# Fifteen of the weight loads issued by ScalarE instead of SyncE

## The chip, the cores and the metric

The kernel runs on all 8 cores of one Trainium2 chip. Each core computes two of the sixteen batches and reads all the weights for itself; the cores do not talk to each other. The metric is the device time of one execution in microseconds, that of the slowest core. The trace is of core 3.

## The reference

The model is one block of three residual layers on `x` of 16 batches by 64 tokens by 1024 features, all in float32:

```
x = x + xattn(layernorm(x), ctx)      # q = xn Wq^T; k, v = ctx Wkv^T; 16 heads of 64, causal; out Wout^T
x = x + attn(layernorm(x))            # q, k, v = xn W + b; 16 heads of 64, no mask; out Wo + bo
x = x + ffn(layernorm(x))             # gelu(xn16 W0^T + b0) -> float16, W1^T + b1 -> float16
```

The causal mask of the first layer reaches only the first 64 context rows, so only these are read. The first-layer query projection, the 256-wide context, the two attentions and a feed-forward layer of 4096 are multiplied with about 61 MB of float32 weights, of which each core reads all, for its 128 tokens.

## The kernel before

**Weight tiles.** The weights are laid out by the host as a stream of 58 tiles, each 128 partitions by 4 blocks by 512 columns of float32, 1 MB. Tiles 0 to 9 belong to the cross-attention (keys 0, queries 1 to 4, values 5, output 6 to 9), 10 to 21 to query, key and value of the self-attention, 22 to 25 to its output projection, 26 to 41 to the up projection and 42 to 57 to the down projection. All engines go through the stream in this order.

**What happens to one tile.** A tile lands in one of `RAW` = 10 slots of `raw` (tile t in slot t mod 10). ScalarE rounds it to float32r (`w_hi`, line 336, `round_tile`), VectorE subtracts the rounded tile from the raw one (`w_lo`, line 507, `lower_piece`), and TensorE multiplies with both halves (line 690, `accumulate`). `w_hi` and `w_lo` have `SPLIT` = 5 slots each. Seven tiles (the set `NATIVE`: 0, 1, 2, 5, 6, 7 and 35) are multiplied from `raw` in float32 with no rounding. Tiles 55, 56 and 57 are moved and worked on in 2, 4 and 4 pieces.

**Loads.** All loads are issued by SyncE in the order of the stream, by `load` in its block (lines 248 to 260), on one DMA queue. Tile t may be issued once its slot is free: when VectorE has made the low half of tile t-10 (semaphore `ready`), or TensorE has multiplied with it, where t-10 is in `NATIVE` (semaphore `used`). SyncE does nothing else between the first loads and the stores of the result.

**Order on ScalarE.** ScalarE's program is written out by hand: `round_to(n)` rounds all tiles up to n that are not rounded yet, and between such calls stand the copies out of PSUM (`take_flat`, `take_T`, `take_values`, `take_probs`, `norm_hi`, `take_hidden`), the exponentials and the GELUs. Around the layer norm between the first and the second layer it reads:

```
            round_to(self_tile(0, 1))       # up to tile 14
            for h in range(HALVES):
                norm_hi(1, h)               # xT_hi, which the first product of the self-attention reads
            round_to(self_tile(0, 1) + 1)   # tile 15
            take_flat(self_tile(0, 0) + 1, self_acc(0, 0), self_t(0, 0))
```

On VectorE the same place reads `norm(1, ...)`, then `lower_to(S_Q + 1)`, which makes the low half of tile 11, then the two `norm_lo(1, h)`. On TensorE, `keep_clock()` runs 13 products on the identity while the norm is made, then the transposes `norm_T(1, h)`, and then `self_part(0, 0, 0, normed=1)`, which waits for `norm_hi`. In the feed-forward layer, ScalarE alternates the rounding of one tile with a GELU or a `take_hidden`.

Of the kernel before, what the change touches and what calls it, by code (L numbers as in the profile page):

```python
# [52 lines left out]
C_O = C_V + 1  # L53
# [8 lines left out]
TILES = DOWN + DOWN_TILES  # L62


NATIVE = {C_K, C_Q, C_Q + 1, C_V, C_O, C_O + 1, UP + 9}
SPLIT_TILES = [t for t in range(TILES) if t not in NATIVE]

IDLE_PRODUCTS = 13
RAW = 10
SPLIT = 5  # L70


# [44 lines left out]
def pieces(t):  # L117

    return BLOCKS if t >= TILES - 2 else 2 if t == TILES - 3 else 1


def transfers(t):

    return pieces(t) if t >= TILES - 3 else 1


def pieces_before(t):
    return sum(pieces(n) for n in SPLIT_TILES if n < t)


def split_use(t):

    return SPLIT_TILES.index(t)


def build(nc, x, ctxT, weights, biases, out):
    with ExitStack() as stack:
        def sb(name, shape, dt=F32):
            return stack.enter_context(nc.sbuf_tensor(name, shape, dt))
# [4 lines left out]
        def sem(name):  # L144
            return stack.enter_context(nc.semaphore(name))


        raw = sb("raw", [P, RAW, BLOCKS, COLS])
        w_hi = sb("w_hi", [P, SPLIT, BLOCKS, COLS], F32R)
        w_lo = sb("w_lo", [P, SPLIT, BLOCKS, COLS], F32R)  # L150

# [51 lines left out]
        x_landed, ctx_landed, bias_landed = sem("x_landed"), sem("ctx_landed"), sem("bias_landed")  # L203
        landed = [sem(f"landed{s}") for s in range(RAW)]
        piece_landed = {(t, n): sem(f"piece_landed{t}_{n}") for t in range(TILES) if transfers(t) > 1 for n in range(pieces(t))}
        hi_done, ready = sem("hi_done"), sem("ready")
# [32 lines left out]
        def piece(t, n):  # L239
            size = BLOCKS // pieces(t)  # L240
            return slice(n * size, (n + 1) * size)
# [4 lines left out]
        @block.sync  # L246
        def _(sp):
            def load(t):
                if t - RAW in NATIVE:

                    sp.wait_ge(used, t - RAW + 1)
                elif t >= RAW:

                    sp.wait_ge(ready, pieces_before(t - RAW + 1))
                if transfers(t) > 1:
                    for n in range(pieces(t)):
                        part = piece(t, n)
                        sp.dma_start(raw[:, t % RAW, part], weights[t, :, part]).then_inc(piece_landed[t, n], 16)
                else:
                    sp.dma_start(raw[:, t % RAW], weights[t]).then_inc(landed[t % RAW], 16)  # L260

            sp.dma_start(res[:], x).then_inc(x_landed, 16)
            sp.dma_start(ctx_T[:], ctxT).then_inc(ctx_landed, 16)
            load(C_K)
            sp.wait_ge(raw_cleared, 1)
            sp.dma_start(bias_raw[0:2 * BIAS_ROWS], biases).then_inc(bias_landed, 16)
            for t in range(C_Q, TILES):
                load(t)
            for n, cols in enumerate(OUT_PARTS):

                sp.wait_ge(res_done, n + 1)
                sp.dma_start(out[:, cols], res[:, cols]).then_inc(stored, 16)
            sp.wait_ge(stored, 16 * len(OUT_PARTS))
# [40 lines left out]
        def _(act):  # L314
            rounded = 0

            def round_to(last):

                nonlocal rounded
                for t in range(rounded, min(last + 1, TILES)):  # L320
                    if t not in NATIVE:
                        round_tile(t)
                rounded = max(rounded, last + 1)

            def round_tile(t):
                if transfers(t) == 1:
                    act.wait_ge(landed[t % RAW], 16 * (t // RAW + 1))
                slot = split_use(t) % SPLIT
                if split_use(t) >= SPLIT:

                    act.wait_ge(used, SPLIT_TILES[split_use(t) - SPLIT] + 1)
                for n in range(pieces(t)):
                    part = piece(t, n)
                    if transfers(t) > 1:
                        act.wait_ge(piece_landed[t, n], 16)
                    nc.scalar.activation(w_hi[:, slot, part], raw[:, t % RAW, part], ACT.Copy).then_inc(hi_done, 1)  # L336

            def norm_hi(n, h):

                use = T_NORM[n] + h  # L340
                act.wait_ge(t_full, use + 1)
                if n == 0:

                    nc.scalar.activation(xT[:, half_blocks(h)].rearrange("p k t -> p (k t)"), bank_t[use % 2][:], ACT.Copy)
                if n < 2:
                    nc.scalar.activation(xT_hi[:, half_blocks(h)].rearrange("p k t -> p (k t)"), bank_t[use % 2][:],
                                         ACT.Copy).then_inc(norm_hi_done, 1)
                else:
                    nc.scalar.activation(xT_hi[:, half_blocks(h)].rearrange("p k t -> p (k t)"), t_f16(use),
                                         ACT.Copy).then_inc(t_taken[use % 2], 1)  # L350
# [43 lines left out]
            take_flat(C_K, A_CK, T_CK, first=True)  # L394
            take_flat(C_K, A_CK + 1, T_CK + 1)
            round_to(C_Q + 2)
            for h in range(HALVES):
                take_T(kT[:, half_blocks(h)], T_CK + h)
            take_flat(C_Q + 1, A_CQ, T_CQ[0])
            round_to(C_Q + 3)  # L400

            act.wait_ge(bias_ready, 1)
# [7 lines left out]
            exp(1)  # L410
            take_values(C_V, A_CV + 1, 1)
            round_to(C_O + 3)
            take_probs(1)
            round_to(S_Q)
# [47 lines left out]

            round_to(UP + SPLIT)
            for g in range(UPS):
# [559 lines left out]
```

## Time and profile before

| | us |
|---|---|
| median of the runs | 199.4 (198.43 to 210.12) |
| the profiled execution's own time | 197.32 |
| its span, first to last instruction, slowest core | 195.6 |
| TensorE busy | 173.8 |
| VectorE busy | 150.8 |
| ScalarE busy | 130.0 |
| the weights' queue, share of 16 DMA engines' time | 94.9% |

The spans of the eight cores lie between 193.6 and 195.6 us, all at a granted clock of 1.00 (one at 0.999). A busy share is a mean over stages with different limits; the views of single stretches say which engine or transfer ends last there. Times in the rows count from the start of the span.

### The profile page before, as it was taken

The numbers are of one execution on the slowest core, as the hardware profiler recorded it, in microseconds if no ns is written. First come the engines' busy times: TensorE is split into PE (matmuls) and PEld (weight loads), VectorE is DVE, ScalarE is ACT, GpSimd is POOL, SyncE is SP. The second block draws the span as 40 slices with busy tenths as digits, with TensorE's granted clock in tenths as the row PEclk, the third lists the DMA queues.
The fourth block names the chain that finished last, engine by engine and source line by source line (L and its number), as shares of the span: only waits on it lengthen the run. The fifth ranks groups of instructions, "written<-read, shape, count | busy, mean of one in ns | idle before, by whom it ended". The sixth has DMA issues, their size and how long they took to land.

```text
span 195.6 us, 2485 instructions; the slowest of 8 cores (193.6 to 195.6 us)
## 1 busy us (share of the span) xinstructions
PE 173.8 (89%) x990; PEld 126.3 (65%) x990; DVE 150.8 (77%) x124; ACT 130.0 (66%) x120; POOL 7.9 (4%) x18
## 2 busy tenths in 40 slices
PE   0389999999999999999999999999999997566991
PEld 0334476655877887877778877776677765444640
DVE  1470457589589997798998789999899867686793
ACT  2222653499663779587388678989899774748391
POOL 3630000000010000000000010000000000000000
PEclk9999999999999999999999999999999999999999
DMA  6899999999999999999999999999999999999923
GB/s 184 258 325 328 337 367 323 357 325 347 354 345 333 347 355 333 345 343 332 320 318 322 343 350 328 343 337 352 342 345 335 338 355 337 357 309 276 274 96 107
DMA packets 10117, 62.22 MB, mean 318 GB/s; under 512 B 1129, under 2 KB 1513, under 8 KB 3067
## 3 DMA queue, kind: packets, MB, share of 16 engines
q1 hardware_dynamic: 10107, 62.08, 94.9%
q8 instruction: 8, 0.13, 0.3%
q14 instruction: 2, 0.02, 0.0%
HBM read 61.55 MB, written 0.52 MB: 317 GB/s over the span
## 4 chain that ended last, share of the span: by engine, by line
PE 34%; issue 30%; DMA 18%; DVE 11%; ACT 4%; SPq 0%; POOLq 0%; POOL 0%; DVEq 0%
PE accs L690 26%; DMA raw<-in_weights 18%; DVE w_lo L507 8%; PE bank_s L690 5%; ACT w_hi L336 3%; PE bank_t L792 1%; DVE stats L526 1%; DVE res L524 1%; PE accs L815 1%; PE accs L709 1%; DVE halfs L534 1%; PE bank_t L956 0%; PE bank_s L780 0%; PE bank_t L764 0%; ACT flat L358 0%
## 5 line engine op out<-in xcount | busy, mean ns | idle before, releaser
L507 DVE TENSOR_TENSOR w_lo<-raw,w_hi 128x2048 fp32r<-128x2048 f32 (+2 forms) x58 | 116.1, 2031 | 20.6 <-ACT w_hi L336 20.5
L336 ACT ACTIVATE w_hi<-raw 128x2048 fp32r<-128x2048 f32 (+2 forms) x58 | 98.8, 1710 | 24.4 <-DMA raw<-in_weights 17.6
L690 PE MATMUL accs<-w_hi,xT_hi 128*128 128x512 f32 x116 | 46.8, 403 | 0.6 <-DVE w_lo L507 0.6
L690 PE MATMUL accs<-w_lo,xT_hi 128*128 128x512 f32 x116 | 45.3, 391 | 0.0
L690 PE MATMUL bank_s<-w_hi,acts 128*128 128x512 f32 x64 | 26.7, 417 | 7.2 <-DVE w_lo L507 7.1
L690 PE MATMUL accs<-w_hi,acts 128*128 128x512 f32 x104 | 31.0, 397 | 0.0
L690 PEld LDWEIGHTS accs<-w_hi,xT_hi 128*128 128x128 f32 x116 | 21.8, 188 | 6.5 <-issue 1.7
L690 PE MATMUL bank_s<-w_lo,acts 128*128 128x512 f32 x64 | 25.0, 391 | 0.0
L690 PEld LDWEIGHTS accs<-w_lo,xT_hi 128*128 128x128 f32 x116 | 21.8, 188 | 4.2
L690 PEld LDWEIGHTS accs<-w_hi,acts 128*128 128x128 f32 x104 | 19.4, 188 | 4.5 <-issue 0.2
L690 PEld LDWEIGHTS bank_s<-w_hi,acts 128*128 128x128 f32 x64 | 12.0, 187 | 15.2 <-DVE w_lo L507 7.8
L690 PE MATMUL accs<-raw,xT 128*128 128x512 f32 x32 | 14.7, 596 | 0.0
L690 PEld LDWEIGHTS bank_s<-w_lo,acts 128*128 128x128 f32 x64 | 12.0, 188 | 1.9
L690 PE MATMUL accs<-raw,ctx_T 128*128 128x512 f32 x16 | 9.6, 744 | 1.4 <-DMA raw<-in_weights 1.4
L358 ACT ACTIVATE flat<-accs 128x512 f32<-128x512 f32 x8 | 4.8, 597 | 8.3 <-PE accs L690 8.3
L690 PEld LDWEIGHTS accs<-raw,xT 128*128 128x128 f32 x32 | 5.8, 190 | 6.3 <-issue 6.2
L730 PE MATMUL bank_t<-ident,turned 128*128 128x128 f32 x16 | 3.1, 353 | 7.7 <-DVE turned L534 7.7
L690 PE MATMUL accs<-w_lo,acts 128*128 128x512 f32 x24 | 9.4, 390 | 0.0
L730 PEld LDWEIGHTS bank_t<-ident,turned 128*128 128x128 f32 x16 | 2.4, 182 | 7.9 <-issue 7.3
L526 DVE BATCH_NORM_STATS2 stats<-res 128x6 f32<-128x512 f32 x6 | 4.1, 692 | 4.4 <-DMA res<-in_x 4.3
L690 PEld LDWEIGHTS accs<-raw,ctx_T 128*128 128x128 f32 x16 | 3.7, 241 | 5.6 <-issue 5.4
L709 PE MATMUL accs<-bias_parts,pick 128*128 128x512 f32 x16 | 6.9, 443 | 0.0
(73 smaller groups left out, 134.2 us busy)
## 6 DMA issues: line engine op xcount, KB each, us to landing
raw<-in_weights SPq DMA_DIRECT2D x55, 1024.0 KB, 18.3
raw<-in_weights SPq DMA_DIRECT2D x8, 256.0 KB, 22.1
raw<-in_weights SPq DMA_DIRECT2D x2, 512.0 KB, 25.9
res<-in_x SPq DMA_DIRECT2D x1, 512.0 KB, 3.5
out<-res SPq DMA_DIRECT2D x1, 256.0 KB, 2.4
out<-res SPq DMA_DIRECT2D x2, 128.0 KB, 2.3
ctx_T<-in_ctxT SPq DMA_DIRECT2D x1, 128.0 KB, 3.3
late<-in_biases SPq DMA_DIRECT2D x1, 72.0 KB
```

The costliest lines, as they stand in the source:

```text
L336: nc.scalar.activation(w_hi[:, slot, part], raw[:, t % RAW, part], ACT.Copy).then_inc(hi_done, 1)
L358: nc.scalar.activation(flat[use % 2][:], acc[a % ACCS], ACT.Copy).then_inc(acc_taken[a % ACCS], 1)
L507: nc.vector.tensor_tensor(w_lo[:, slot, part], raw[:, t % RAW, part], w_hi[:, slot, part].bitcast(F32), ALU.subtract).then_inc(ready, 1)
L524: nc.vector.tensor_tensor(res[:, cols], res[:, cols], acc[bank], ALU.add).then_inc(acc_taken[bank], 1)
L526: last = nc.vector.bn_stats(stats[:, h, :], res[:, cols])
L534: nc.vector.tensor_scalar(dst[:, cols], res[:, cols], mv[:, 0:1], rstd[:], ALU.subtract, ALU.mult).then_inc(xn_done, 1)
L690: last = nc.tensor.matmul(bank, tokens, w, start=start and n == 0, stop=stop and n == len(passes) - 1)
L709: nc.tensor.matmul(bank, pick[:, row], bias_parts[:, half_cols(h)], start=True, stop=False)
L730: last = nc.tensor.transpose(bank_t[use % 2][:, here], xn[:, cols], ident[:])
L792: last = nc.tensor.transpose(bank_t[use % 2][:, i * P:(i + 1) * P], two, ident[:])
L815: last = nc.tensor.matmul(into[b][head, cols], v[own, dims], turned[own, g, own], start=True, stop=True)
```

## The change

SyncE skips the loads of the tiles in `BY_SCALAR`: every second tile from 21 to 51 but tile 45, whose slot is freed by TensorE: fifteen tiles (21, 23, ..., 43, 47, 49, 51). ScalarE issues each of them on its own DMA queue, inside `round_to`, right behind the rounding of the tile eight places ahead in the stream. It first waits for the same thing that SyncE waited for, the low half of tile t-10. For tile 43 the place eight ahead is tile 35, which is not rounded, so the load stands behind the rounding of tile 34 and the `take_hidden` that follows it.

```
+AHEAD = 8
+BY_SCALAR = [t for t in range(C_O + 15, TILES - 6, 2) if t - RAW not in NATIVE]
...
             def load(t):                                   # SyncE
+                if t in BY_SCALAR:
+                    return
                 if t - RAW in NATIVE:
...
                 for t in range(rounded, min(last + 1, TILES)):   # ScalarE, round_to
                     if t not in NATIVE:
                         round_tile(t)
+                    if t + AHEAD in BY_SCALAR:
+                        load(t + AHEAD)
...
+            def load(t):                                   # ScalarE
+
+                act.wait_ge(ready, pieces_before(t - RAW + 1))
+                nc.scalar.dma_start(raw[:, t % RAW], weights[t]).then_inc(landed[t % RAW], 16)
```

## Rows read from the trace of the kernel before

**Rows 1.** The page: its head, section 1, and the DMA lines of section 2

```profile
span 195.6 us, 2485 instructions; the slowest of 8 cores (193.6 to 195.6 us)
...
DMA  6899999999999999999999999999999999999923
GB/s 184 258 325 328 337 367 323 357 325 347 354 345 333 347 355 333 345 343 332 320 318 322 343 350 328 343 337 352 342 345 335 338 355 337 357 309 276 274 96 107
```

**Rows 2.** Busy time by stretch: us and instructions of each engine, clock, DMA share

```profile
core 3: us, PE busy (x) PEld busy (x) DVE busy (x) ACT busy (x) POOL busy (x), PEclk, DMA share, GB/s
57.00:109.00 52.00, 51.75 (x355) 41.59 (x354) 47.31 (x35) 35.76 (x32) 0.00 (x0) 1.00 1.00 335
110.00:150.00 40.00, 39.69 (x204) 30.54 (x203) 37.98 (x24) 35.81 (x33) 0.55 (x1) 1.00 1.01 343
...
170.00:180.00 10.00, 6.45 (x25) 4.45 (x26) 7.12 (x5) 6.55 (x5) 0.00 (x0) 1.00 1.00 310
```

**Rows 3.** Waits in the stretch 150 to 180: us, times, longest

```profile
ACT w_hi L336 <- DMA raw<-in_weights: 9.5, 10, 1.8
```

**Rows 4.** Timeline of ScalarE, 138 to 180: roundings of tiles 44, 45, 49, 54

```profile
147.81 1.95 ACT L336 ACTIVATE w_hi<-raw 128x2048 fp32r<-128x2048 f32 x1
...
150.44 1.92 ACT L336 ACTIVATE w_hi<-raw 128x2048 fp32r<-128x2048 f32 x1 [0.19 <-DMA raw<-in_weights]
...
162.59 1.92 ACT L336 ACTIVATE w_hi<-raw 128x2048 fp32r<-128x2048 f32 x1 [1.37 <-DMA raw<-in_weights]
...
178.01 2.86 ACT L336 ACTIVATE w_hi<-raw 128x2048 fp32r<-128x2048 f32 x2 [0.57 <-DMA raw<-in_weights]
```

**Rows 5.** Timeline of ScalarE, 48 to 66: tiles 13, 14, norm_hi, tile 15

```profile
50.94 1.92 ACT L336 ACTIVATE w_hi<-raw 128x2048 fp32r<-128x2048 f32 x1 [0.80 <-DMA raw<-in_weights]
54.01 1.91 ACT L336 ACTIVATE w_hi<-raw 128x2048 fp32r<-128x2048 f32 x1 [1.15 <-DMA raw<-in_weights]
57.17 1.09 ACT L346 ACTIVATE xT_hi<-bank_t 128x512 fp32r<-128x512 f32 x2 [1.25 <-PE bank_t L730]
61.03 1.92 ACT L336 ACTIVATE w_hi<-raw 128x2048 fp32r<-128x2048 f32 x1 [2.77 <-PE accs L690]
```

**Rows 6.** Timeline of VectorE, 48 to 66: low half of 11, norm_lo, 12 to 14

```profile
56.80 2.29 DVE L507 TENSOR_TENSOR w_lo<-raw,w_hi 128x2048 fp32r<-128x2048 f32 x1
59.00 1.28 DVE L540 TENSOR_TENSOR acts<-bank_t,xT_hi 128x512 fp32r<-128x512 f32 x2
60.20 6.69 DVE L507 TENSOR_TENSOR w_lo<-raw,w_hi 128x2048 fp32r<-128x2048 f32 x3
```

**Rows 7.** Timeline of SyncE's issues, 59 to 60 and 117 to 118: tiles 21, 38

```profile
59.11 0.33 SPq L260 DMA_DIRECT2D raw<-in_weights  x1
...
117.46 0.33 SPq L260 DMA_DIRECT2D raw<-in_weights  x1
```

**Rows 8.** Timeline of TensorE, 50 to 66: transposes, first bias product, first weight product

```profile
56.48 1.11 PE L730 MATMUL bank_t<-ident,turned 128*128 128x128 f32 x8 [0.33 <-DVE turned L534]
57.35 0.47 PE L709 MATMUL accs<-bias_parts,pick 128*128 128x512 f32 x1
57.83 0.50 PE L690 MATMUL accs<-w_hi,xT_hi 128*128 128x512 f32 x1
```

**Rows 9.** Timeline of TensorE, 10 to 22: first and second group of eight products

```profile
10.68 5.74 PE L690 MATMUL accs<-raw,ctx_T 128*128 128x512 f32 x8 [1.36 <-DMA raw<-in_weights]
16.26 3.60 PE L690 MATMUL accs<-raw,xT 128*128 128x512 f32 x8
```

**Rows 10.** Timeline of VectorE, 113 to 190: tiles 28 to 37; 54 and 55; 56 and 57

```profile
115.14 20.10 DVE L507 TENSOR_TENSOR w_lo<-raw,w_hi 128x2048 fp32r<-128x2048 f32 x9
...
179.95 4.56 DVE L507 TENSOR_TENSOR w_lo<-raw,w_hi 128x2048 fp32r<-128x2048 f32 x3 [0.19 <-ACT w_hi L336]
185.59 5.19 DVE L507 TENSOR_TENSOR w_lo<-raw,w_hi 128x512 fp32r<-128x512 f32 x8 [1.07 <-ACT w_hi L336]
```

**Rows 11.** The page, sections 3 and 6: queues; issues and their time to landing

```profile
q1 hardware_dynamic: 10107, 62.08, 94.9%
q8 instruction: 8, 0.13, 0.3%
...
raw<-in_weights SPq DMA_DIRECT2D x55, 1024.0 KB, 18.3
...
out<-res SPq DMA_DIRECT2D x2, 128.0 KB, 2.3
```

**Rows 12.** Timeline of ScalarE in the up projection, 120 to 129

```profile
120.42 1.91 ACT L336 ACTIVATE w_hi<-raw 128x2048 fp32r<-128x2048 f32 x1
122.22 0.59 ACT L460 ACTIVATE acts<-bank_t 128x512 fp32r<-128x512 f16 x1
122.70 1.92 ACT L336 ACTIVATE w_hi<-raw 128x2048 fp32r<-128x2048 f32 x1
...
128.23 0.60 ACT L470 ACTIVATE halfs<-accs 128x512 f16<-128x512 f32 x1 [0.84 <-PE accs L690]
```

**Rows 13.** All waits of core 3: TensorE's weight loads that waited on issue

```profile
PEld accs L690 <- issue: 15.3, 48, 1.7
...
PEld bank_s L690 <- issue: 5.4, 5, 1.7
```

## The prediction, made before the change was run

> **What bounds the kernel now.** I read the page first: the DMA line stands at 9 or more in tenths from the third slice to the third from last, at 309 to 367 GB/s and only in the last two of these at 275 [rows 1]. The busy time by stretch says it sharper: the DMA share is 1.00 in all three stretches shown, while TensorE is 99.5% busy from 57 to 109 and 65% from 170 to 180 [rows 2]. So the transfers never stop, but who ends last changes. From 57 to 109 it is TensorE (51.75 of 52.00 us). In the up projection, VectorE and ScalarE go in step: nine low halves in 20.10 us, 2.23 each [rows 10], and ScalarE rounds a tile every 2.28 us with a copy or a GELU between [rows 12]. From tile 45 on it is the stream: its rounding at 150.44 waits for the landing, and in the next 30 us ten roundings do, 9.5 us in all [rows 3, 4]. Tile 44 had not waited. Landings come every (178.01 - 150.44) / 9 = 3.06 us there, every (150.44 - 54.01) / 31 = 3.11 from tile 14 on [rows 4, 5]. Consumption needs 2.23 to 2.28, so a delay made in the middle is paid back at about 0.8 us a tile in the tail. The sum is therefore about three things: where a delay arises, whether the stream ever runs dry, and in which order tiles land.
>
> **SyncE's side.** Fifteen issues of 0.33 us [rows 7] leave SyncE. They were on nobody's path: the median load took 18.3 us from issue to landing [rows 11], so five or six tiles stood queued. Gain: 0. SyncE's later loads no longer stand behind the skipped ones; each still waits for its own slot, so it goes out at most as early as one tile's work, 2 to 3 us, into a queue that is full. Cover: the backlog; if that is gone, this is worth those 2 to 3 us.
>
> **ScalarE's load of tile 21: a new wait on the path.** It stands behind the rounding of tile 13, which ends at 50.94 + 1.92 = 52.9 [rows 5], and waits for the low half of tile 11, which ends at 56.80 + 2.29 = 59.1 [rows 6], exactly when SyncE issued it, 59.11 [rows 7]. ScalarE stands 6.2 us. Queued behind it: the rounding of tile 14 (was 54.01), then the two norm_hi (were 57.17). New times: issue 59.1 + 0.33, rounding of 14 to 61.4, first norm_hi at 61.4 instead of 57.2, so **4.2 us late**. TensorE needs it at once: the transposes end at 57.6 and the first weight product stood at 57.83 [rows 8]. VectorE's norm_lo, then tile 12, move by about 3 us. As TensorE is full until 109, nothing in the middle gives the 4.2 back.
>
> **TensorE's clock after that gap.** It would idle from 57.8 to 62.0, with keep_clock already over. The granted clock in all stretches is 1.00, the 2.4 GHz level [rows 2], and no row shows such a gap within the kernel. Bounds: 0, or what the start shows, where the first eight products took 5.74 us and the next eight 3.60 [rows 9], so 2.1. Part of the first was a wait for landings; I take 0 and keep 2.1.
>
> **The other fourteen loads.** Tile 23's waits for the low half of tile 13, the second of three that take from 60.20 to 66.9, so until 64.7, 1.7 us behind the rounding of 15 [rows 5, 6], and stands ahead of a take_flat whose transposes TensorE comes to only after the next tile: hidden. 25 to 41, 47, 49 and 51 wait for a low half that is ready when the rounding eight behind ends: nothing but the issue, 0.33 each [rows 7] if ScalarE stands for it, 0 if it overlaps the running activation. In the middle ScalarE is busy 35.8 of 52 us [rows 2], so that is hidden. In the up projection it is full [rows 12]: six loads, 2.0 us, plus 0.5 for tile 43's, which has a rounding less before it: the low half of 33 is the sixth of the nine from 115.14, so ends at 128.5, and the GELU behind the load had started at 128.23 [rows 10, 12]. Total delay at tile 44: 4.2 + 2.0 + 0.5 = 6.7 us (between 4.2 and 8.8): its rounding at 154.5 instead of 147.81.
>
> **Does the stream run dry?** The tightest place is the second norm. Tile 38 was issued at 117.46 [rows 7]; tile 37 landed at 150.44 - 8 x 3.11 = 125.6. A transfer needs some 2.3 us beyond its data (that of 128 KB took 2.3, [rows 11]). Margin: 125.6 - 117.5 - 2.3 = **5.8 us**, against 4.2 of delay. It holds, narrowly. Dry cost: 0.
>
> **The order of landing: the term that decides.** Before, one queue kept the stream's order. Now odd tiles are on a queue of their own. Bounds: both queues served by time of issue, then tile 46 lands as before, about 150.44 + 3.1 = 153.5; or the odd queue gets its share at once, then 47, 49 and 51 overtake it: they are issued right behind the roundings of 39, 41 and 43, of which the last ends at about 154.5 and each other one 2 x 2.28 + 0.33 = 4.9 earlier, so at 144.7, 149.6 and 154.5. In that case tiles 0 to 46, 47, 49 and 51 are the first fifty, and 46 lands when the fiftieth, tile 49, landed before: 162.6 [rows 4]. I take this end. The row nearest to it: the small instruction queue moved its 8 packets in the same time as the loads' queue of 10107 [rows 11], and no weight load of TensorE waited longer than 1.7 us on issue [rows 13]; behind an 18 us backlog they would have. The Trainium skill's "DMA: Bandwidth & Descriptors", section "Queues, rings and completion order", states that each DMA engine takes turns between the queues that have work, packet by packet; by that rule tile 46 lands at 162.6 and the sum is 200.8, by service in order of issue 199.4.
>
> In the middle the same overtaking makes even tiles late, but there the 4.2 us stall has moved the need for them as well, and five slots of rounded tiles stand between. Cost: 0; without that cover up to four tiles' landings, 12 us, as four odd tiles can be ahead.
>
> **The sum.** Without the overtaking: tile 44's low half at 158.8, tile 46's two of 2.23 later, 163.2; seven more, then 4.56 and 5.19 [rows 10]: 188.6, before the 190.8 at which VectorE ended before. The 6.7 us are paid back in full. With it: 162.6, rounding 1.92, eight low halves of 2.23 = 17.8 (46 to 53), 4.56 (54, 55), 5.19 (56, 57): 192.1 against 185.59 + 5.19 = 190.8. **+1.4 us.** What follows (last products, output) is unchanged. The span goes to 197.0 and the profiled execution's own time from 197.32 to 198.7. That execution was 2.1 us under the median of the runs, 199.4; on the median's scale it is 199.4 + 1.4 = **200.8 us**.
>
> **Rivals.**
> - *Nothing happens* (0.14). The queues are served by time of issue, the change doesn't reorder anything, and the tail absorbs the stall: 199.4. For it: issue times hardly move. Against: rows 11 and 13.
> - *The second queue moves more bytes* (0.10). For it: single slices reach 367 GB/s against 343 in the middle of the stream [rows 1, 2]; if all did from 59 to 189, 130 x (1 - 343 / 367) = 8.5 us go, half of it gives 195. Against: the DMA share is already 1.00 [rows 2], there is no gap for a queue to fill. The skill's same page, section "Issuing engines are not separate DMA queues", says that loads issued from several engines run on the same 16 and save the issuing time alone; by it this case is empty.
> - *The stream runs dry at the second norm* (0.20), the one on the slow side. Place: between the landing of 37 and 38. Price: every us of delay above the 5.8 of margin goes one to one into the end. The stall gives 4.2, the slow clock up to 2.1, nine loads between 57 and 117 up to 0.33 each if they all stand on the path: 9.3. Then 3.5 us dry and 200.8 + 3.5 = 204.3. It decides from 5.8, and passes 2% (203.4) from 8.4.
> - *Two interleaved queues move less* (0.10). The rate of the stretch from 57 to 109, 335 GB/s, is already 8 under the next one, and 310 occurs [rows 2]. At 328, 5% less, over 130 us: +6, 206 to 207. Against: nothing but that packets and engines stay the same.
>
> **Chances.** Forecast 0.46, rivals 0.14, 0.10, 0.20, 0.10. A difference under 2% (4.0 us) can hardly be told from no change here. Faster by over 2%: most of the second rival, 0.08. Slower: over half of the third (0.12) and all of the fourth, 0.22. Within 2%: 0.70. The range reaches to 196.0 (most of the second rival) and to 206.0 (all of the third); what is left out is some 0.06 below and 0.08 above. The forecast's own range is 199 to 202.5.
>
> **What would show it.** The first norm_hi at 61.4, with ScalarE's idle time ahead of tile 14 up to 59.4: the stall. TensorE at 1.00 behind it: the clock. Odd tiles' issue to landing near 7 us, even tiles' longer than before: the overtaking. Roundings of even tiles in the tail that wait some 4 us, odd ones that don't wait. DMA share 1.00 between 115 and 130: not dry. VectorE's last low half near 192. The forecast is wrong if norm_hi stays at 57, if landings keep the stream's order, or if the 345 GB/s of the tail move by more than 2%.

## The result, and the profile after

The changed kernel took 200.43 us in the median (200.21 to 200.53, 4 runs), the kernel before 198.92 in the same comparison. The ratio is **1.0131, with a 95% interval of 1.009 to 1.0172**: 2.6 us slower (1.8 to 3.4). The medians lie closer: the 198.92 has a 210.12 in it, and without that it is 198.43, 2.0 us below. The profiled execution took 200.21 us, with a span of 198.5 on core 2; before it was 197.32 and 195.6. (Executions in which the cores of a die ran at a granted clock near 0.87 took some per cent longer and are part of no ratio here: the 210.12, all of the first four experiments, seven of eight of the fifth, and a few single ones.)

The page of the changed kernel: its head, two lines of section 2, the two load queues of section 3 and two lines of section 6.

```profile
span 198.5 us, 2485 instructions; the slowest of 8 cores (196.9 to 198.5 us)
...
PEclk9999999999996699999999999999999999699999
DMA  6899999999999999999999999599999999998923
GB/s 167 263 325 335 358 347 329 355 334 350 348 348 343 340 335 343 355 348 294 307 332 315 357 327 327 188 304 310 350 327 345 355 322 352 358 344 273 325 99 106
...
q1 hardware_dynamic: 7947, 46.35, 69.1%
q10 hardware_dynamic: 2160, 15.73, 24.1%
...
raw<-in_weights SPq DMA_DIRECT2D x40, 1024.0 KB, 19.2
raw<-in_weights ACTq DMA_DIRECT2D x15, 1024.0 KB, 11.6
```

Three things are new against [rows 1]. The granted clock falls in slices 13 and 14 (60 to 69 us) and once in the tail. The DMA line, 9 without a break before, has a 5, with 188 GB/s, in slice 26 (124 to 129 us). And the loads of ScalarE's queue land 11.6 us after their issue in the median, those of SyncE's 19.2.

**The stall.** Timeline of ScalarE in the changed kernel, 48 to 72 us, then that of TensorE, 56 to 72 us (start, duration; L342 is the rounding, L347 the new issue, L357 norm_hi):

```profile
51.55 1.92 ACT L342 ACTIVATE w_hi<-raw 128x2048 fp32r<-128x2048 f32 x1 [0.48 <-PE accs L701]
60.04 0.37 ACTq L347 DMA_DIRECT2D raw<-in_weights  x1
60.51 1.91 ACT L342 ACTIVATE w_hi<-raw 128x2048 fp32r<-128x2048 f32 x1 [7.04 <-DVE w_lo L518]
62.33 1.07 ACT L357 ACTIVATE xT_hi<-bank_t 128x512 fp32r<-128x512 f32 x2
```

```profile
58.27 0.47 PE L720 MATMUL accs<-bias_parts,pick 128*128 128x512 f32 x1
62.96 0.79 PE L701 MATMUL accs<-w_hi,xT_hi 128*128 128x512 f32 x1 [4.21 <-ACT xT_hi L357]
63.55 0.63 PE L701 MATMUL accs<-w_lo,xT_hi 128*128 128x512 f32 x1
...
68.06 0.39 PE L701 MATMUL accs<-w_hi,xT_hi 128*128 128x512 f32 x1
```

The engines ran 0.9 us later here than in the execution before, from the first eight products on, which took 6.54 us instead of the 5.74 of [rows 9]. With that taken out, norm_hi starts at 61.4 (57.17 in [rows 5]). TensorE waits 4.21 us, and then works through tile 10 at 0.63 us a product instead of 0.39 (one starts every 0.43 us instead of every 0.23, which is the 1.2 GHz level instead of 2.4): 62.96 to 68.06 is 5.1 us for what took 2.9 before. So 4.2 us of stall and 2.2 us of slow clock: the low half of tile 28 ends at 124.7, 7.3 us later than before, of which 0.9 is the late start.

**The dry stream.** Busy time by stretch of the changed kernel (same columns as [rows 2]), and the DMA view of 124 to 126.5 us:

```profile
57.00:68.00 11.00, 6.46 (x22) 4.98 (x22) 8.07 (x7) 2.88 (x3) 0.00 (x0) 0.69 1.00 348
...
118.00:128.00 10.00, 9.69 (x61) 8.12 (x60) 9.20 (x11) 7.33 (x9) 0.55 (x1) 1.00 0.77 252
128.00:160.00 32.00, 32.00 (x154) 23.95 (x152) 30.54 (x14) 29.75 (x26) 0.00 (x0) 1.00 0.99 332
```

```profile
DMA packets 29, 0.15 MB, mean 59 GB/s; under 512 B 12, under 2 KB 12, under 8 KB 12
...
raw<-in_weights SPq DMA_DIRECT2D x1, 1024.0 KB, 6.5
```

The DMA share of 118 to 128 is 0.77, and from 124 to 126.5 only 0.15 MB moved: the data of the stream up to tile 37 was in (36 landed at 125.0, 37 at 125.9). Tile 38, issued at 124.8, took 6.5 us on an empty queue, so it landed at 131.2, 5.4 us behind tile 37 instead of 3.1. That is 2.3 us of transfer time.

Not all cores of this execution were so dry. Core 3, the same stretches, and its last low halves:

```profile
57.00:68.00 11.00, 6.79 (x26) 5.33 (x25) 8.07 (x6) 4.39 (x4) 0.00 (x0) 0.84 1.01 346
118.00:128.00 10.00, 9.69 (x60) 7.80 (x59) 9.27 (x9) 8.14 (x9) 0.55 (x1) 1.00 0.93 320
...
170.55 22.59 DVE L518 TENSOR_TENSOR w_lo<-raw,w_hi 128x2048 fp32r<-128x2048 f32 x17 [1.32 <-ACT w_hi L342]
```

It has the same stall of 4.21 us, but only seven slow products behind it. Tile 38 landed 3.0 us behind 37, and tile 46 at 162.7, the forecast's number. Still VectorE ended at 193.1 and the span is 198.1, 2.5 us longer than that of core 3 before. Over the eight cores, VectorE ended at 193.7 to 194.0 on the three driest (DMA share 0.72 to 0.77) and at 192.4 to 193.1 on the other five (0.86 to 0.93); before, at 189.2 to 191.0. So the dry stream is worth some 1 us at the end, an estimate from one execution, and most of the loss is there without it.

**The overtaking.** The DMA view of 60 to 64 us, right behind the issue of tile 21, and that of 76 to 90 us (queue: packets, MB, share of 16 engines):

```profile
q1 hardware_dynamic: 184, 1.36, 97.7%
q10 hardware_dynamic: 1, 0.01, 0.9%
```

```profile
q10 hardware_dynamic: 326, 2.41, 51.1%
q1 hardware_dynamic: 329, 2.42, 47.8%
```

Once packets of both are under way they share evenly. But the load of tile 21, issued at 60.04 on its empty queue, had its first full packets at 64.0, some 4 us later, while the other queue went on alone. Timeline of ScalarE, 156 to 182 us, and of VectorE, 160 to 194:

```profile
158.38 1.92 ACT L342 ACTIVATE w_hi<-raw 128x2048 fp32r<-128x2048 f32 x1 [0.84 <-DMA raw<-in_weights]
...
164.68 1.92 ACT L342 ACTIVATE w_hi<-raw 128x2048 fp32r<-128x2048 f32 x1 [3.90 <-DMA raw<-in_weights]
...
166.98 1.90 ACT L342 ACTIVATE w_hi<-raw 128x2048 fp32r<-128x2048 f32 x1
169.20 11.05 ACT L342 ACTIVATE w_hi<-raw 128x2048 fp32r<-128x2048 f32 x6 [0.33 <-DMA raw<-in_weights]
```

```profile
166.63 27.11 DVE L518 TENSOR_TENSOR w_lo<-raw,w_hi 128x2048 fp32r<-128x2048 f32 x19 [4.00 <-ACT w_hi L342]
```

Tile 46 is rounded at 164.68, the moment it lands, after ScalarE has waited 3.90 us for it; tile 47, which had overtaken it, follows at once. From there VectorE makes nineteen low halves in 27.11 us without a gap and ends at 193.74, where before it ended at 190.8 with gaps in between [rows 10]. That 3.0 us is the difference of the spans, 2.9.

### The profile page after: what moved, and what is told of

Its sections match the earlier page's. It is cut to its first block, busy times and chain, and to the rows that moved or that the text cites. A ratio compares the mean times of both kernels' runs of the same rounds, so it can differ in the third digit from the quotient of the medians.

```text
span 198.5 us, 2485 instructions; the slowest of 8 cores (196.9 to 198.5 us)
## 1 busy us (share of the span) xinstructions
PE 176.0 (89%) x990; PEld 130.1 (66%) x990; DVE 150.1 (76%) x124; ACT 129.4 (65%) x120; POOL 7.9 (4%) x18
## 4 chain that ended last, share of the span: by engine, by line
PE 33%; issue 33%; DMA 14%; DVE 14%; ACT 3%; SPq 1%; POOLq 0%; POOL 0%; DVEq 0%
PE accs L701 26%; DMA raw<-in_weights 14%; DVE w_lo L518 11%; PE bank_s L701 4%; ACT w_hi L342 2%; PE bank_t L803 1%; DVE stats L537 1%; DVE res L535 1%; PE accs L826 1%; PE accs L720 1%; DVE halfs L545 1%; PE bank_t L967 0%; PE bank_s L791 0%; PE bank_t L775 0%; ACT v L376 0%
## 5 line engine op out<-in xcount | busy, mean ns | idle before, releaser
L342 ACT ACTIVATE w_hi<-raw 128x2048 fp32r<-128x2048 f32 (+2 forms) x58 | 98.3, 1707 | 27.0 <-DMA raw<-in_weights 10.5
L701 PE MATMUL accs<-w_hi,xT_hi 128*128 128x512 f32 x116 | 47.8, 412 | 5.0 <-ACT xT_hi L357 4.2
L701 PE MATMUL accs<-w_lo,xT_hi 128*128 128x512 f32 x116 | 46.3, 399 | 0.0
L701 PE MATMUL accs<-w_hi,acts 128*128 128x512 f32 x104 | 31.6, 403 | 0.0
L701 PE MATMUL bank_s<-w_lo,acts 128*128 128x512 f32 x64 | 26.0, 406 | 0.0
L701 PEld LDWEIGHTS accs<-w_lo,xT_hi 128*128 128x128 f32 x116 | 22.4, 193 | 4.3
L701 PEld LDWEIGHTS accs<-w_hi,acts 128*128 128x128 f32 x104 | 20.0, 193 | 4.6 <-issue 0.2
L701 PEld LDWEIGHTS bank_s<-w_lo,acts 128*128 128x128 f32 x64 | 12.6, 197 | 2.5
L701 PE MATMUL accs<-raw,ctx_T 128*128 128x512 f32 x16 | 10.4, 799 | 1.1 <-DMA raw<-in_weights 1.1
## 6 DMA issues: line engine op xcount, KB each, us to landing
raw<-in_weights SPq DMA_DIRECT2D x40, 1024.0 KB, 19.2
raw<-in_weights ACTq DMA_DIRECT2D x15, 1024.0 KB, 11.6
```

Source lines behind the costliest of these rows:

```text
L701: last = nc.tensor.matmul(bank, tokens, w, start=start and n == 0, stop=stop and n == len(passes) - 1)
```

## The experiments

For the first four there is no ratio. They are told together, and only landings are read from them.

**Tile 21 back to SyncE; tile 21 alone; the tail's three alone; the stall filled with work.** Edits to the changed kernel:

```
e1: -range(C_O + 15, TILES - 6, 2)   +range(C_O + 17, TILES - 6, 2)
e2: +BY_SCALAR = [21]
e3: +BY_SCALAR = [47, 49, 51]
e4: behind the two norm_T(1, h):  +keep_clock(17)
```

> The changed kernel with the load of tile 21 given back to SyncE, the other fourteen as in the change. Theory (three terms: ScalarE's wait for the low half of tile 11 delays TensorE by 4.2 us; its clock falls in that gap, 2.1 us more; the sum, 6.4 us, passes the margin of the stream at tile 38, which stands dry for about 2 us; and in the tail the odd tiles overtake tile 46): the first norm_hi is back at 57 to 58, the granted clock is 1.00 from 57 to 68, tile 38 lands 3 us after 37, VectorE's last low half is near 192: ratio to the kernel before 1.007 (1.004 to 1.010). Rival (the second queue in itself costs, by its rate or by ScalarE's issues): still 1.013, with the DMA rate of 68 to 114 below that of before. Rival (the stall is everything): 1.000.

> Only the load of tile 21 is ScalarE's, all others are SyncE's. Theory: the stall of 4.2 us, the clock's 2.1 and a dry stream at tile 38 of about 2 us, and no overtaking in the tail; the roundings of the last tiles wait for landings in order. The stream ends 2 us later, ratio 1.010 (1.005 to 1.014). Rival (only the overtaking costs, delays of the middle are paid back): 1.000. Rival (second queue in itself): 1.000.

> Only tiles 47, 49 and 51 are ScalarE's. Theory: nothing happens up to tile 45; then 47 and 49 land ahead of 46, which lands some 6 to 9 us later than before, VectorE is then full to the end: last low half near 192 instead of 190.8, ratio 1.006 (1.003 to 1.009). Rival (landings keep the order of issue, or VectorE pays it back): 1.000.

> The changed kernel with 17 more products on the identity behind the transposes norm_T(1, h), 4.0 us of work in the gap in which TensorE waits for norm_hi. Theory: the granted clock stays at 1.00, tile 10 is multiplied in 2.9 us instead of 5.1, the delay at tile 28 is 4.2 instead of 6.4 us, below the margin of 5.8, so tile 38 lands 3 us after 37. What is left is the overtaking: ratio 1.007 (1.004 to 1.010). Rival (the clock's 2.1 us are hidden, and the end is set by the overtaking alone): 1.013 as the change.

Medians: 203.2, 210.2, 203.8 and 207.6 us beside 204.6 of the kernel before: two below it and two above. Nothing on the sizes is taken from them. The order of landing can be read: with three tiles on the second queue, tile 46 landed at 162.4 to 163.8 on cores 4 to 7. Three of the edits are repeated below on another chip. The fourth, the whole change with the stall filled, is not; below, only tile 21's part of it is filled.

**Tile 21 alone** (e2's kernel).

> Only the load of tile 21 is ScalarE's, on another chip than the first time. There (granted clock 0.87 on one die) it was 210.2 against 204.6 of the kernel before. Theory for a chip at full clock: the stall of 4.2 us and the clock's 2.1, a stream dry for about 2 us behind tile 37, landings in order after it, the last tiles waiting for them: ratio 1.010 (1.005 to 1.015). Rival (delays of the middle are paid back in the tail): 1.000. Rival (TensorE is short of time to the end, as in the first run): 1.020 and more.

One execution counts, the profiled one: 200.4 us against a median of 197.7 before, 1.014, without an interval. Busy time by stretch:

```profile
57.00:68.00 11.00, 6.59 (x22) 5.13 (x23) 8.06 (x7) 2.88 (x3) 0.00 (x0) 0.69 1.02 351
118.00:128.00 10.00, 9.69 (x61) 8.09 (x60) 9.20 (x11) 7.33 (x9) 0.55 (x1) 1.00 0.70 233
```

One load in the wrong place makes the stall, the clock of 0.69 and the dry stream (0.70). The same execution holds a comparison: on cores 0 and 6 the clock of that stretch was 0.84 and the DMA share 0.95, and their spans are 195.6 and 195.1 us, where the other six have 196.2 to 198.5. Tile 38 landed 6.4 us behind 37; tile 21 had overtaken 19 and 20, all others landed in order, and the last roundings waited for landings as before, only later: on the slowest core the stream ended at 192.7 instead of 189.4.

**Tiles 47, 49 and 51 alone** (e3's kernel).

> Only tiles 47, 49 and 51 are ScalarE's, on another chip than the first time, where tile 46 landed at 162.4 and the time was 203.8 against 204.6. Theory: 46 again lands near 162, and VectorE is full from there to the end, last low half near 192 instead of 190.8: ratio 1.006 (1.003 to 1.009). Rival (two queues bring the last tile in earlier than one, which outweighs the overtaking, as the first run's 187.5 for the last landing suggests): 0.996 to 1.000, last landing 2 us before the 189.4 of the kernel before.

1.0166 (1.0142 to 1.019), well above the 1.006 expected and outside its range. Tile 46 landed at 163.1 and VectorE's last low half ended at 192.2, as expected, but this time it did not set the end. TensorE's wait on line 967, 140 to 170 us (us in all, times, longest), and the stretches behind it:

```profile
PE bank_t L967 <- ACT halfs L481: 7.6, 2, 4.5
```

```profile
167.00:180.00 13.00, 13.00 (x55) 10.76 (x54) 13.00 (x7) 12.63 (x8) 0.00 (x0) 0.89 0.98 328
180.00:195.00 15.00, 15.00 (x59) 12.45 (x57) 12.18 (x13) 8.25 (x12) 0.00 (x0) 0.81 0.38 122
```

The GELUs stand behind the roundings of tiles 43 and 45 on ScalarE. Those wait for overtaken landings, so TensorE waits 7.6 us for two GELUs. Behind each wait its products took 0.63 us, and in the last 28 us, in which it was busy without a gap, it was granted 0.89 and 0.81: on this core TensorE ended last.

**The change without tile 21** (e1's kernel).

> The change without tile 21 on ScalarE's queue, on another chip than the first time, where it was 203.2 against 204.6. Theory (stall, clock and dry stream gone, overtaking left): ratio 1.006 (1.003 to 1.009), granted clock 1.00 from 57 to 68, tile 38 landing 3 us after 37. Rival (the stall with its consequences is all that costs): 1.000 or below. Rival (the second queue in itself costs): 1.013.

1.0106 (1.0083 to 1.013): outside the range of the theory (to 1.009) and with neither rival (1.000, 1.013). TensorE's timeline, 84 to 99 us, and busy time by stretch:

```profile
91.60 1.12 PE L803 MATMUL bank_t<-ident,late 128*128 128x128 f32 x4 [4.79 <-ACT kT L381]
92.37 0.78 PE L701 MATMUL accs<-w_hi,xT_hi 128*128 128x512 f32 x1
```

```profile
57.00:68.00 11.00, 11.00 (x52) 8.72 (x50) 11.00 (x7) 6.05 (x7) 0.00 (x0) 1.00 0.98 343
84.00:98.00 14.00, 9.21 (x41) 7.00 (x41) 6.57 (x4) 6.19 (x7) 0.00 (x0) 0.76 1.00 328
118.00:128.00 10.00, 9.69 (x61) 8.11 (x60) 9.20 (x11) 7.33 (x9) 0.55 (x1) 1.00 0.76 257
```

The stall at 57 is gone, and another of the same size has come at 86.8: with the need for them no longer moved, the overtaken tiles 20 and 22 landed too late (22 at 89.1, where it was 79.3 in the kernel before), the copy of the keys (L381) stands behind the rounding of 22, and TensorE waits 4.79 us for it. The clock falls in the same way, and the stream is as dry at 118 to 128 as in the change. One cause had covered the other. On core 1 of this execution TensorE waited only 1.6 us there; its clock stayed at 1.00 from 84 to 98, its DMA share at 1.00 from 118 to 128, and its span is 195.9 us against 198.4.

**Tile 21 alone, with the gap filled.**

```
 BY_SCALAR = [21]
             for h in range(HALVES):
                 norm_T(1, h)
+            keep_clock(17)
```

> Only the load of tile 21 is ScalarE's (which took 200.4 in its undisturbed execution against 197.7 of the kernel before, tile 38 landing 6.4 us after 37), and 17 products on the identity, 4.0 us, fill the gap in which TensorE waits for norm_hi. Theory (the gap's slow clock adds 2.1 us, and these carry the stream past the point where it runs dry): granted clock 1.00 from 57 to 68, tile 28's low half 2 us earlier than in the run without the filling, tile 38 4 to 5 us after 37 instead of 6.4, ratio 1.004 (1.000 to 1.008) instead of 1.013. Rival (the 4.2 us of waiting alone dry the stream): still 1.012.

1.0036 (1.0001 to 1.0071), as the theory had it. Busy time by stretch:

```profile
57.00:68.00 11.00, 10.26 (x67) 8.90 (x66) 8.06 (x7) 4.73 (x4) 0.00 (x0) 1.00 0.99 341
118.00:128.00 10.00, 9.69 (x58) 7.76 (x57) 9.27 (x9) 8.15 (x10) 0.55 (x1) 1.00 0.91 299
```

The stall is still there (norm_hi at 62.4) but the clock stays at 1.00, tile 28's low half ends 2.0 us earlier, tile 38 is issued at 122.6 and lands 2.9 us behind 37. For tile 21 alone, the slow clock was what carried most of the delay past the margin (the DMA share is 0.91 here, against 0.70).

**The change without the tail's three.**

```
-range(C_O + 15, TILES - 6, 2)   +range(C_O + 15, TILES - 12, 2)
```

> The change without 47, 49 and 51 on ScalarE's queue: twelve loads, 21 to 43. Theory: stall, slow clock, dry stream behind tile 37 as in the change; no overtaking in the tail, so the last tiles wait for their landings, which come 2 to 3 us later than before. Ratio 1.012 (1.009 to 1.016), about that of the change, as the two costs do not add up: the later of two chains sets the end. Rival (costs add up): 1.000 to 1.006.

1.0092 (1.0059 to 1.0126), near the low end of what was expected; its interval and that of the whole change overlap. The profiled execution, at 198.49 us among the shortest (the median is 199.76), had a shorter slow stretch than the change (0.84 granted from 57 to 68 instead of 0.69), tile 38 landed 4.6 us behind 37, and the last tiles waited for landings in order.

**All fifteen, six places ahead.**

```
-AHEAD = 8   +AHEAD = 6
```

> All fifteen loads on ScalarE's queue, each six places ahead instead of eight, so each is issued two tiles later: tile 21's stands behind the rounding of 15 and behind norm_hi. Theory: norm_hi back at 57 to 58, and odd tiles can overtake at most three even ones instead of four. Even tiles of the middle still land late by some 6 us, so TensorE waits for one there if its cover is gone; tile 46 lands 3 us earlier than with eight. Ratio 1.004 (0.998 to 1.010). Rival (any second queue costs 2 us): 1.011 as the others.

1.0011 (0.9981 to 1.0041): no difference that can be measured. ScalarE's timeline, 56 to 66 us, and busy time by stretch:

```profile
56.91 1.09 ACT L357 ACTIVATE xT_hi<-bank_t 128x512 fp32r<-128x512 f32 x2 [1.27 <-PE bank_t L741]
60.77 1.92 ACT L342 ACTIVATE w_hi<-raw 128x2048 fp32r<-128x2048 f32 x1 [2.77 <-PE accs L701]
60.80 0.38 ACTq L347 DMA_DIRECT2D raw<-in_weights  x1
```

```profile
84.00:98.00 14.00, 13.14 (x120) 10.42 (x119) 13.08 (x13) 8.65 (x9) 0.00 (x0) 1.00 1.00 328
118.00:128.00 10.00, 10.00 (x51) 7.95 (x50) 10.00 (x5) 9.27 (x8) 0.00 (x0) 1.00 0.99 344
```

The load of 21 is issued 0.03 us into the rounding of 15, behind norm_hi, and neither stall happens; the stream is never dry (0.99). Overtaking is still there: tile 46 landed at 161.0, and VectorE ended at 191.9. A second queue with fifteen loads costs nothing that can be measured, then; when its loads are issued does. Six places ahead moves two things at once, what stands behind a load's wait on ScalarE and how many even tiles it overtakes (at most three instead of four). Tile 21 alone shows what the first costs; this run does not part them.

**The second queue at the start only.**

```
 (the kernel before)
             sp.dma_start(res[:], x)
-            sp.dma_start(ctx_T[:], ctxT)
             load(C_K)
-            sp.wait_ge(raw_cleared, 1)
-            sp.dma_start(bias_raw[0:2 * BIAS_ROWS], biases)
 (ScalarE, first)
+            nc.scalar.dma_start(ctx_T[:], ctxT)
+            act.wait_ge(raw_cleared, 1)
+            nc.scalar.dma_start(bias_raw[0:2 * BIAS_ROWS], biases)
```

> The kernel before, where ScalarE's queue carries only the context and the biases at the start, and SyncE does not wait for the cleared rows: weight tile 1 is issued 0.6 us earlier. The DMA share of 4 to 6 us was 0.82, so 0.4 us of transfer time are to be had, and what ends last is the stream: ratio 0.998 (0.995 to 1.000). Rival (the start is bound by the data of x and of tile 0, whatever their queue): 1.000.

1.0016 (0.9982 to 1.005), where 0.998 was expected: nothing. The DMA share of 4 to 6 us went from 0.82 to 0.86, and the stream still ended at 189.5. No version beat the kernel before.

**The tail's three, with the last two GELUs a rounding earlier.**

```
 BY_SCALAR = [47, 49, 51]
                 take_hidden(g)
-                round_to(UP + (g + 1) * PARTS + SPLIT)
+                round_to(UP + (g + 1) * PARTS + SPLIT - (g in (UPS - 3, UPS - 2)))
```

> Only tiles 47, 49 and 51 are ScalarE's (that took 1.0166 of the kernel before), and the last two GELUs stand one rounding earlier: ahead of those of tiles 43 and 45 instead of behind them. Theory (with overtaken tiles landing late, a rounding that waits for one holds back the GELU behind it; TensorE stops for 4.5 us, its clock falls, and it ends last): the wait of TensorE on the last GELU is gone, tiles 45 and 46 still land near 160 and 163, VectorE's last low half stays near 192, and the end follows it as in the kernel before: ratio 1.008 (1.004 to 1.012). Rival (the late landings alone cost the 3.2 us): 1.016.

1.011 (1.0082 to 1.0138), below the 1.0166 of the same three loads. TensorE's wait for the GELU, 140 to 170 us, then two stretches, and VectorE's last run of low halves:

```profile
PE bank_t L967 <- ACT halfs L481: 3.6, 1, 3.6
```

```profile
167.00:180.00 13.00, 11.47 (x45) 7.67 (x44) 13.00 (x7) 12.67 (x8) 0.00 (x0) 1.00 0.98 319
180.00:195.00 15.00, 13.80 (x56) 9.79 (x55) 14.45 (x16) 9.46 (x14) 0.00 (x0) 1.00 0.40 141
```

```profile
166.31 27.08 DVE L518 TENSOR_TENSOR w_lo<-raw,w_hi 128x2048 fp32r<-128x2048 f32 x19 [0.70 <-ACT w_hi L342]
```

One of two waits is gone, not both: the other GELU now stands behind the rounding of 44, which waits too. The clock is 1.00 in the last 28 us, and VectorE is the one that ends last, at 193.4 instead of near 192, with the same nineteen low halves in 27.1 us. So about a third of what those three loads cost (1.0110 against 1.0166, on two chips) went with the GELU behind a waiting rounding and the clock that followed; the rest stays with the late landings and with the wait that is left, and these two were not told apart.

## Why the prediction was right, and where it missed

The time was inside the range (200.43; 196 to 206), the sign was the forecast's, and 1.0131 is 2.6 us, where +1.4 was forecast, a little under the interval's lower end. On core 2 the path was the forecast's: the stall, then tile 46 landing late, then VectorE full to the end. The error of size has two parts: the dry stream, some 1 us by the comparison of the cores, which two missed terms together let happen, and on the other cores the overtaking, which cost more than its term (VectorE ended 2.4 us later on core 3, with hardly any dryness). How they share the 2.6 us is not shown closer than that.

- **SyncE's side, 0:** nothing in the traces speaks against it.
- **Tile 21's wait, 4.2 us:** TensorE waited 4.21, on all eight cores. Right, and shown: with the load two roundings later it is gone.
- **TensorE's clock, 0 taken, bound 2.1:** missed. The granted clock fell to 0.69 over 57 to 68 and cost 2.2 us. The bound from the start of the kernel [rows 9] was the right price; taking 0 from the fact that no row showed such a gap was the mistake, since no gap like it had been made yet. Tile 21 alone, with the gap filled, shows the price by itself: 1.0036 instead of about 1.014.
- **ScalarE's issues, 0.33 each in the up projection, 2.5 in all:** missed the other way. Timeline of ScalarE in the changed kernel, 124 to 150 us:

```profile
130.12 1.92 ACT L342 ACTIVATE w_hi<-raw 128x2048 fp32r<-128x2048 f32 x1
131.37 0.33 ACTq L347 DMA_DIRECT2D raw<-in_weights  x1
131.93 0.59 ACT L481 ACTIVATE halfs<-accs 128x512 f16<-128x512 f32 x1
...
136.21 0.60 ACT L481 ACTIVATE halfs<-accs 128x512 f16<-128x512 f32 x1 [1.40 <-DVE w_lo L518]
```

  The issue falls inside the running rounding and the GELU follows 1.81 us behind the rounding's start, as it does where there is no issue: price 0. Tile 43's wait shows (1.40 ahead of a GELU); it moved the roundings of 36 to 39 by 0.7 us, and at tile 40 that was made up. The delay at tile 44 was forecast at 6.7 and came out at 7.3, 6.4 without the late start. That the sum is near is luck: the clock, taken at 0, cost 2.2, and the issues, taken at 2.5, cost nothing.
- **The margin of the stream, 5.8 us, dry cost 0:** missed; with the clock's term it let in the dry stream. A load on an empty queue takes 6.5 us from issue to landing, of which 3.1 is its place in the stream; 3.4 must be kept, not the 2.3 of a small store. The margin was 125.6 + 3.1 - 6.5 - 117.5 = 4.7. The delay without the late start was 6.4, so 1.7 should be lost, with it 2.6; measured 2.3 on core 2. The third rival had this place and this mechanism, to be added to the forecast; its decision point was 1.1 too high and its issues of ScalarE were no part of it.
- **The order of landing, tile 46 at 162.6:** the mechanism is right. With three tiles on the second queue, tile 46 landed at 163.1 and 164.4, with six places ahead at 161.0; in the change at 162.7 on core 3 and, behind the dry stream, at 164.66 on core 2. The count was one off: tile 51 landed behind tile 46 in the change, not ahead of it, but 15.5 of the 15.7 MB of its queue had moved by then. From this landing to VectorE's end 29.5 us were forecast; it was 29.1 on core 2, but 30.5 on core 3, where VectorE waited 1.32 us more for tile 48, which had been overtaken as well. The forecast had VectorE full from tile 46 on. What the Trainium skill's "DMA: Bandwidth & Descriptors" states under "Queues, rings and completion order", turns between the queues that have work, the trace agrees with once both move: 2.41 and 2.42 MB in 76 to 90 us. What was not foreseen is the 4 us before the first packet: the odd tiles took 11.6 us from issue to landing, not near 7.
- **The middle, 0, because the stall covers the overtaking:** right for the change, and the run without tile 21 shows what is under the cover: a stall of 4.8 us, and the same dry stream.

The parts alone cost about as much as the whole (2.7, 3.3, 2.1 and 1.8 us against 2.6). That is what chains do that meet at one end: the later one sets it. In the change, two of them are in series (dry stream, then tile 46), and only that adds. This is argued from the traces of the slowest cores; the intervals of these runs are too wide to show it.

Of the rivals, service by time of issue is out by the order of landing. The faster one had nothing to stand on: the rate is 346 GB/s from 76 to 90 us with one queue and with two, and from 68 to 114 it is 331 with two and 337 with one. What the Trainium skill's "DMA: Bandwidth & Descriptors" says under "Issuing engines are not separate DMA queues", that the same 16 engines serve both, agrees with this. The fourth rival, two queues that move less, needs more words, as the prediction named a move of over 2% in the tail as a sign that it is wrong. The kernel before, to be set beside the 332 GB/s shown above:

```profile
128.00:160.00 32.00, 32.00 (x150) 24.15 (x149) 29.09 (x14) 28.75 (x25) 0.00 (x0) 1.00 1.00 343
```

So the sign is there in this stretch, 3% less at a DMA share of 0.99. But from 150 to 180 it is 341 against 333, and over 130 to 182 it is 329 against 333. A lasting loss of 5% is out; one of 1 to 2% is not, but with all fifteen loads on the second queue, six places ahead, the rate over 130 to 182 was 338 and the time that of the kernel before.

## What to carry to other kernels

A load that is given to a second queue is two changes: it joins the order of the engine that issues it, and it leaves the order of the stream. Ask what stands behind its wait on that engine, and which earlier tiles it will overtake; issuing it a little later (six places ahead instead of eight) removed the stall and the dry stream here. A delay in a kernel bound by its transfers costs little until the backlog of the queue is used up, and then the transfers themselves come late; compute that margin with a full load's issue-to-landing time on an empty queue, and price the clock of every new gap on TensorE.

## What was not expected of the hardware

- A gap of 4.2 to 4.8 us on TensorE was followed by products of 0.63 us instead of 0.39, but not by equally many on all cores: a whole tile on core 2 of the changed kernel (granted clock 0.69 from 57 to 68 us), seven products on core 3 (0.84), behind the same gap of 4.21 us.
- A transfer issued on an idle queue while the other had a backlog got its first full packets 3.6 to 4.1 us later, on the slowest core of nine runs. With nothing else moving, those of tile 38 came after 1.5 us (core 2 of the changed kernel). Tile 21 landed 11.0 us after its issue.
- ScalarE's DMA issue of 0.33 us costs it nothing where its semaphore has come: it runs beside the activation ahead of it (issue at 131.37 inside the rounding of 130.12 to 132.04).
- Why TensorE was granted only 0.89 and 0.81 in the last 28 us of the run with tiles 47, 49 and 51, busy throughout, and not in the one with the GELUs moved, is open. Of that execution's eight cores, two (4 and 5) had 0.79 and 0.83 from 160 to 195 us, the others 0.89 to 1.00.
